# Seven single tiles ahead of the last four pairs in a routed attention and expert block

## The diff under test

The items are renumbered: pairs are items 0 to 27 and 35 to 38, and singles are items 28 to 34. `column(k)` gives the column of the table for item k, so the tokens of each item and the table stay as they were. The counts of the semaphores follow the new order. Neither the products nor the loads nor their number change.

```diff
+    SINGLE_0 = PAIRS - 4
+    SINGLE_1 = SINGLE_0 + SINGLES
...
     def single(k):
-        return k >= PAIRS
+        return SINGLE_0 <= k < SINGLE_1
+
+
+    def column(k):
+        return k if k < SINGLE_0 else PAIRS + k - SINGLE_0 if k < SINGLE_1 else k - SINGLES
...
         def gelus(k):
-            return 2 * k if k <= PAIRS else 2 * PAIRS + k - PAIRS
+            return 2 * k - min(max(k - SINGLE_0, 0), SINGLES)
...
-                row = nc.values_load(item_row_i[0:1, k:k + 1], engines=[sp.engine], min_val=0,
+                row = nc.values_load(item_row_i[0:1, column(k):column(k) + 1], engines=[sp.engine], min_val=0,
...
-                    j = k - PAIRS
+                    j = k - SINGLE_0
...
-                    act.wait_ge(up_done, 2 * k + q + 1)
+                    act.wait_ge(up_done, gelus(k) + q + 1)
...
-                dve.wait_ge(xs_hi_ready, k + 1)
+                dve.wait_ge(xs_hi_ready, k + 1 - min(max(k - SINGLE_0, 0), SINGLES))
...
-                own[k] = nc.values_load(expert_i[0:1, k:k + 1], engines=[pe.engine], min_val=0,
+                own[k] = nc.values_load(expert_i[0:1, column(k):column(k) + 1], engines=[pe.engine], min_val=0,
...
-                    pe.wait_ge(w1_own_loaded[k - PAIRS], 16)
+                    pe.wait_ge(w1_own_loaded[k - SINGLE_0], 16)
                     for c in range(HC):
-                        last = pe.matmul(UP[0][:, c * P:(c + 1) * P], w1_own[:, k - PAIRS, c * P:(c + 1) * P],
+                        last = pe.matmul(UP[0][:, c * P:(c + 1) * P], w1_own[:, k - SINGLE_0, c * P:(c + 1) * P],
```

## The program it belongs to

```python
xn = layernorm(x)
s = causal_softmax_attention(xn @ Wq, xn @ Wk, xn @ Wv)      # per sequence, 256 x 256
e = argmax(xn @ Wg + bg)                                     # one expert per token
g = silu(gelu(xn @ W1[e]) @ W2[e])
out = x + s * g
```

## The kernel as it stood

| | |
|---|---|
| median of 3 runs | 239.59 us |
| profiled execution, its own time | 239.71 us |
| its span in the trace | 238.0 us |
| TensorE matmul busy | 217.4 us (91%) |
| VectorE, ScalarE, GpSimd busy | 172.2, 147.3, 151.1 us |
| TensorE busy in 110 to 220 us | 10.00 of each 10 us, 9.98 in the last ten |
| TensorE busy in 220 to 230 us | 4.95 us |
| granted clock | 1.00 of full speed from 100 to 220 us |

### Profiler output for the unedited kernel

The page is one execution under the profiler, slowest core; times in us unless marked ns, Lnnn a source line. Parts: engine busy times, 40 slices in busy tenths (PEclk is TensorE's granted clock), DMA queues, the critical chain, the costliest instruction groups (busy, mean ns, idle before and its releaser), DMA issues.

```text
span 238.0 us, 6074 instructions
## 1 busy us (share of the span) xinstructions
PE 217.4 (91%) x1791; PEld 202.0 (85%) x1791; DVE 172.2 (72%) x739; ACT 147.3 (62%) x359; POOL 151.1 (63%) x184
## 2 busy tenths in 40 slices
PE   6979999999999999969999999999999999999800
PEld 2758999999998899759999999999999999999700
DVE  5889999789799984826789976667666676656600
ACT  2567899789979899675544555445554455534300
POOL 6342778787878777774677765556655566567430
PEclk9999999999999999999999999999999999999975
DMA  6999983333343349976986676555553656666100
GB/s 163 278 295 377 311 282 132 138 131 139 120 149 124 143 149 335 381 286 246 334 273 168 203 212 174 159 159 172 150 157 109 177 165 181 157 202 202 62 0 0
DMA packets 33854, 45.19 MB, mean 190 GB/s; under 512 B 3979, under 2 KB 27791, under 8 KB 33824
## 3 DMA queue, kind: packets, MB, share of 16 engines
q1 hardware_dynamic: 26736, 27.82, 40.7%
q0 software_dynamic: 6368, 16.85, 19.4%
q10 hardware_dynamic: 720, 0.14, 0.4%
HBM read 24.39 MB, written 20.86 MB: 190 GB/s over the span
## 4 chain that ended last, share of the span: by engine, by line
PE 71%; DVE 11%; DMA 5%; ACT 3%; issue 3%; POOL 2%; SPq 1%; POOLq 1%; DVEq 0%
PE bank L1035 23%; PE bank L1017 6%; PE bank L1018 6%; PE bank L1019 6%; PE bank L914 4%; PE bank L929 4%; PE bank L923 4%; PE bank L937 3%; PE bank L998 3%; PE bank L949 2%; PE bank L951 2%; PE bank L950 2%; PE bank L928 2%; PE bank L904 2%; DMA out_dram<-rows 2%
## 5 line engine op out<-in xcount | busy, mean ns | idle before, releaser
L426 POOL DMA_INDIRECT out_dram<-rows x71 | 69.1, 973 | 44.2 <-DVE rows L815 29.5
L414 POOL DMA_INDIRECT sorted_rows<-rows,place x64 | 63.6, 993 | 21.7 <-issue 20.2
L1035 PE MATMUL bank<-w_sb,hidden 128*128 x568 | 69.8, 275 | 0.0
L1035 PEld LDWEIGHTS bank<-w_sb,hidden 128*128 128x128 f32 x568 | 66.5, 192 | 0.1
L512 ACT ACTIVATE hidden<-bank,h_scale 128x512 f32<-128x512 f32 x64 | 42.9, 687 | 8.4 <-PE bank L1019 8.4
L520 ACT ACTIVATE tanh_y<-bank 128x256 f32<-128x256 f32 (+1 forms) x39 | 14.2, 364 | 43.8 <-PE bank L1035 43.8
L1017 PE MATMUL bank<-xs_hi,w_hi 128*128 128x256 f16 x128 | 34.9, 273 | 2.3 <-ACT hidden L512 1.8
L1019 PE MATMUL bank<-xs_hi,w_lo 128*128 128x256 f16 x128 | 34.9, 273 | 0.0
L1018 PE MATMUL bank<-xs_lo,w_hi 128*128 128x256 f16 x128 | 34.9, 273 | 0.0
L803 DVE SCALAR_TENSOR_TENSOR y_gate<-tanh_y,bank 128x256 f32<-128x256 f32 (+1 forms) x39 | 15.5, 397 | 25.4 <-ACT tanh_y L520 25.0
L791 DVE TENSOR_SCALAR xs_hi<-bank 128x256 f16<-128x256 f32 x32 | 13.6, 424 | 11.5 <-PE bank L998 11.3
(11 more groups left out here) (163 smaller groups left out, 442.4 us busy)
## 6 DMA issues: line engine op xcount, KB each, us to landing
rows<-sorted_rows SPq DMA_DIRECT2D x32, 386.0 KB, 4.0
sorted_rows<-pad_row SPq DMA_DIRECT2D x9, 386.0 KB, 7.1
rows<-in_L_attn_X_dram SPq DMA_DIRECT2D x6, 512.0 KB, 7.2
w_all<-in_L_ffn_W_dram SPq DMA_DIRECT2D x1, 2048.0 KB, 10.8
w_sb<-in_L_ffn_W_dram SPq DMA_DIRECT2D x4, 512.0 KB, 10.4
rows<-in_L_ffn_W_dram SPq DMA_DIRECT2D x7, 256.0 KB, 3.3
rows<-sorted_rows SPq DMA_DIRECT2D x7, 193.0 KB, 2.6
out_dram<-rows POOLq DMA_INDIRECT x71
```

The lines of the kernel that those rows point to most:

```text
L414: pool.indirect_dma_start(out=buf[:, :], in_=rows[:, t, :], in_offset=None, out_offset=bass.IndirectOffsetOnAxis(ap=place[:, t:t + 1], axi ...
L426: pool.indirect_dma_start(out=out_rows, in_=tile_in[:, k % RC, h, 0:D], in_offset=None, out_offset=bass.IndirectOffsetOnAxis(ap=tile_in[:, ...
L1035: last = pe.matmul(DOWN[s][:, h * D:(h + 1) * D], own_h, w2_sb[:, c, bass.ds(own[k], D)], start=(c == 0), stop=(c == HC - 1))
```

## A guess before measuring

The prediction took TensorE, busy without a gap from 110 to 220 us, as the bound. It summed 239.6 + 2.3 (end) + 1.7 (passage) = 243.6 us, and said 243.4 us, range 241.7 to 245.2.

## On the chip

The edit cost 2.0% of the run time.

The changed kernel took 246.07 us (median of 6 runs, 244.02 to 248.61), the kernel before beside it 239.84 us (239.58 to 240.72). The ratio of the comparable runs (248.61 us is left out as a slow one) is 1.0205, with a 95% interval of 1.0166 to 1.0244; on 239.84 us that is 4.9 us, or 244.8 us. The kernel is slower for certain; whether by more than 2% is not settled. The executions of the changed kernel differ more than those of before: a span of 242.3 us at a mean granted clock of 0.978 in the shortest, 245.0 us at 0.970 in the one that was profiled (246.73 us of device time).

The account below looks back on a forecast made before the run.

Parts of the forecast that it names:

- The end: Behind TensorE's end: four scatters left instead of two, the last over at 5.8 us instead of 3.5, 2.3 us longer.
- The passage: Singles to pairs: item 35's load must wait until item 27's output has landed, so TensorE waits about 1.5 us.
- The operand of a pair behind a short down product: At the passage: a single's short down product hides less of splitting a pair's operand, some 0.2 us more.
- The strongest way not to be slower: Item 35's rows in time, 0.2 us wait gone, one more scatter left: about 240.6 us; within half a per cent 0.06.
- The sum: Whole kernel: 239.6 us of before plus 2.3 at the end and 1.7 at the passage, no term for the front.

## Afterwards

### Why the prediction was right in direction and mechanism, and low in size

The kernel became slower, by 2.05% (1.66% to 2.44%), and the main cause is the longer row of output scatters behind TensorE's end: 2.5 us of it, shown by taking two of the four away, which brings the stretch behind TensorE's end from 15.4 us back to 12.9 us, where it was 12.85 us before. The second cause is that TensorE waits for rows at the passage from singles to pairs, and behind it for the splitting of a pair's operand into two float16 parts, 1.5 to 1.8 us in the two traces of the changed kernel. With both kinds of help, two scatters fewer and the first pair's rows loaded earlier into a place of their own, the kernel took 241.5 us beside 239.7 us of the kernel before. The prediction said 243.4 us, range 241.7 to 245.2 us; the median was 246.07 us, above the range, and the ratio applied to the kernel before gives 244.8 us, inside it.

- **The end: two scatters before, four after, 2.3 us.** Right. The last scatter was forecast to be over 5.8 us behind TensorE and was over 6.0 us behind it, against 3.5 us before; the stretch grew by 2.52 and 2.57 us. The spacing of the four starts was right in sum (1.49, 1.27 and 1.28 us, 4.04 us together, against 4.1 us in the forecast). What was a little small is the first start, 0.99 us and not 0.8 us behind TensorE, as item 37's sum ended 0.19 us behind it. That the four stand in a row depends on both pairs: with only one pair at the end the last scatter was over 5.03 us behind TensorE, and there it was the pair's own sum, 1.99 us behind TensorE, that held it up. The Trainium skill ("Perfetto Trace Analysis", section "DMA Instruction — SWDGE (GPSIMD)") states that the profiled end of such an instruction is the last descriptor written, not the data moved. The trace agrees that the data lands later: the scatter that starts at 206.00 is shown as 0.97 us, and it landed at 208.92.

- **The passage: the first pair behind the singles loads only when the item eight places back has been sent, 1.5 us.** Right in kind and near in size: TensorE stood for 1.26 and 1.17 us, and the time from the transpose of the item ahead to that pair's was 1.67 and 1.34 us longer than without a wait. What was incomplete is the reason. With a place of its own for that item, 0.64 us of wait stayed, since SyncE issues loads in order and the single's load ahead of it waited for the ring too. With its load put ahead of the last two singles' there was no wait for it, and 0.68 us for a single instead. TensorE takes 1.9 us for each single behind the first two, while a pair's rows take 3.2 and 4.2 us to land there and may be asked for only when the eighth item back is out; the singles use up the lead that the loads have. Before, the same shortage showed as a single step that took 2.35 us in place of 1.89 us, since the program ended there.

- **The operand of a pair behind a short down product, 0.2 us.** Right in kind and too small. It comes at two items. From one transpose to the next they take 2.82 and 2.76 us, where 2.42 us is the estimate without a wait (from the steps of the kernel before: 3.32 + 1.89 - 2.79), so it costs some 0.7 us. The forecast of 1.7 us for the whole passage met the measured 1.80 and 1.47 us partly by luck: the splitting cost 0.5 us more than forecast, and 0.46 us that the kernel before lost among its singles fell away, which the sum did not count.

- **The strongest way not to be slower, that the rows arrive in time and item 37's scatters drain ahead of TensorE's end.** It did not come: item 37's sum ended 0.2 us after TensorE's end, and the rows were late. The waits for a single's own weights grew shorter or went (0.17 us on the weight load in the profiled execution, none in the second trace), but came back with 0.38 us in the run with two scatters fewer.

- **The sum took the first 111 us as those of before.** This is the step that missed most. In the profiled execution (246.73 us) these 111 us were 2.68 us longer, though the items are the same there: TensorE's granted clock went from 1.00 to 0.50 of its full rate (1.2 in place of 2.4 GHz) from 107 to 111 us, which with 0.08 us of longer wait cost 1.74 us, and 0.94 us were lost ahead of 99.4 us. The same program in a second trace kept 1.00 there and took 244.69 us, with 0.96 us lost at the front. So the fall doesn't come in every execution of the new order; whether the new order makes it more frequent is open. The kernel before has no trace with a fall, but 5 of 13 of its runs had a mean clock of 0.971 or 0.972 where the others had 0.979 to 0.983, and took 241.2 to 242.6 us where the others took 239.3 to 240.7 us. With forecast terms of 2.3 and 1.7 us against measured ones of 2.5 and 1.8 us, the front is most of the difference between 243.4 us and the profiled execution's 246.73 us; the five runs beside it have no trace that divides their times. What makes the front differ from execution to execution was not found: in seven traces the transpose of item 3 starts between 111.37 and 112.37 us, and at 114.09 us in the one with the fall. The Trainium skill ("TensorE: Matmul & The Clock Gate", section "Part 1: The HAM clock gate") states that a gate sets the array's clock to one of two rates by how busy it has been lately. The trace agrees as to the two rates and as to the fall coming behind a wait, of 1.85 us; a wait of 1.77 us in the kernel before, and one of the same 1.85 us in the second trace of the changed kernel, were followed by none.

### What to carry to other kernels

At the end of a program count the instructions that the last items leave to the engine that finishes last, and follow the last item's own chain beside them: the later of the two sets the end. Here two pairs left four scatters, and the row of them was the later one (6.0 us behind TensorE); with one pair its own sum was (5.0 us). In a ring of buffers with loads in order, short items use up the lead of the loads, so whatever stands behind them can wait. Here a buffer of its own halved the wait of one item (0.64 us left of 1.2 to 1.3), and an earlier load besides moved it to a neighbour (0.68 us).

### What the runs showed of the hardware

Output scatters that stand ready start 1.27 to 1.28 us apart on GpSimd, with 0.97 us of each shown busy; behind one that is shown busy for 1.1 to 1.2 us the next starts 1.4 to 1.5 us later. Behind an idle GpSimd the first starts about 0.8 us after the sum that it waits for. Landing takes 2.2 to 4.8 us from the start, 2.7 us in the median of the 71 scatters of the changed kernel's first trace.

A wait of TensorE for rows cost more than the idle time that the trace shows: 1.17 us of it made the time from one item's transpose to the next 1.34 us longer in the second trace of the changed kernel, and 0.68 us made one 0.85 us longer in the run with a ninth place and an early load.

Unexpected was the fall of TensorE's clock to half for some 3 us in one of two traces of the same program, behind a wait of 1.85 us that the other trace has as well. And the same passage cost from 1.5 to 2.6 us in three executions with the same loads, as rows and weights landed earlier or later.
